# Second layer's attention: projections and output over units 0 to 2, v by halves, product over units 3 to 7

## The chip, the cores and the metric

The kernel runs on one core of a Trainium2 chip. Its time is device microseconds of one execution, and lower is better. TensorE (PE) multiplies matrices into PSUM, in this kernel VectorE (DVE) and ScalarE (ACT) read PSUM, GpSimd (POOL) works on SBUF alone, and SyncE (SP) issues the transfers (DMA). Each engine executes its own instructions in order; semaphores order engines against each other.

## What is computed

A model of two layers on an input of 4 sequences of 1024 tokens with 128 features. Each layer has an attention and a feed-forward part behind a modulated layer norm. The change lies in the second layer's attention, which is

```
q = (h @ Wq).reshape(b, s, 16, 64);  k, v alike
scores = einsum('bqhd,bkhd->bhqk', q, k) / 8 - 50 * causal
attn = softmax(scores, axis=-1)
out = einsum('bhqk,bkhd->bqhd', attn, v).reshape(b, s, 16 * 64)
x = x + gate * (out @ Wr)
```

Then follow two layers of local attention with an MLP each, which the change does not touch.

## The kernel before

The function attention1 handles 64 jobs, one for each sequence and head. Two jobs that follow each other, 2p and 2p + 1, are heads of one pair p, and their values v are computed together. A job has eight units; a unit is the scores of 128 queries against all 1024 keys. All engines loop over jobs J and units w, and what stands beside the scores is written out by hand for each unit. The index is a pipeline: while scores of job J are made, the product of job J - 1, the output of job J - 2 and the projections of job J + 1 are made too.

PSUM has eight banks. Two pairs of banks take the scores of two units in turn, so the scores of a unit wait for the exps of the unit before the last. The other four, the item banks, take everything else: all four take the product from its first to its last step, and before that q, k, v and the output.

One unit goes so. TensorE makes the scores in three rounds of high and low parts (L946). VectorE adds the mask and takes the row minimum (L1027). ScalarE makes the exponentials with their row sums (exps, L1057). VectorE turns the result by blocks (turn, L1033), for the product (L979), which has 16 steps in a job. ScalarE copies the product out of PSUM (take_out, L1080, to out_T); TensorE multiplies this by the output weights (output, L969, eight tiles); ScalarE copies it (take_output, L1087); GpSimd scales it and adds it to x (L930, L933).

q and k of the next job are projected (project, L954) to PSUM. ScalarE copies each out twice (split): rounded to the high part (L1063) and whole (L1066). GpSimd takes the difference as the low part (low, L910). Scores use two halves of 64 rows of the array, so the halves of q's two parts must also stand in the other rows: swap_halves has SyncE issue four transfers (L896). v of two heads is projected in one go in odd jobs (values, L962) and copied out (L1073); SyncE then spreads v of one job by 16 transfers (spread_values, L888).

SyncE's queue holds, for each job J in this order: load_output(J), two transfers; spread_values(J), which waits for v and for the product of job J - 2; swap_halves(J + 1). The scores of job J + 1 begin only when all four transfers of the swap have landed:

```python
if w == 0:
    pe.wait_ge(lo_done, 2 * (J + 1))
    pe.wait_ge(q_in[J % 2], 64 * (J // 2 + 1))
```

Before, TensorE's units hold beside the scores: 0 the output of job J - 2; 1 the q projection; 2 the k projection and in odd jobs all of v; 3 nothing; 4 to 7 four product steps each.

Of the kernel before, what the change touches and what calls it, by code (L numbers as in the profile page):

```python
# [17 lines left out]
P = 128  # L18
# [787 lines left out]
def attention1(nc, g, own):  # L806
# [10 lines left out]
    with ExitStack() as ctx:  # L817
# [23 lines left out]
        v_in = [sem(f"v_in{n}") for n in range(2)]  # L841
        w_out_done = sem("w_out_done")
        q_in = [sem(f"q_in{n}") for n in range(2)]
# [13 lines left out]

        Q_BANK, K_BANK, V_BANK = 3, 0, (1, 2)

        def split_bank(n):  # L860
            return item_bank((Q_BANK, K_BANK)[n])

# [8 lines left out]
        with nc.Block() as block:  # L871

            @block.sync
            def _(sp):
                def load_output(J):
                    head = J % HEADS
                    if J >= 2:
                        sp.wait_ge(w_out_done, J - 1)
                    for rows in HALVES:
                        sp.dma_start(w_raw[J % 2][rows, :], g.w1_out[head * HD:(head + 1) * HD, :]).then_inc(w_raw_in[J % 2], 16)  # L880

                def spread_values(J):
                    sp.wait_ge(v_done, J // 2 + 1)
                    if J >= 2:
                        sp.wait_ge(product_done, J - 1)
                    for a in range(4):
                        for c in range(4):
                            sp.dma_start(v_all[J % 2][32 * a:32 * a + 32, :, c, :], v_own[J // 2 % 2][32 * c:32 * c + 32, :, J % 2, :])\  # L888
                                .then_inc(v_in[J % 2], 16)

                def swap_halves(J):
                    sp.wait_ge(whole_done, 2 * J + 1)
                    sp.wait_ge(lo_done, 2 * J + 1)
                    for part in q_parts[J % 2]:
                        for c in range(2):
                            sp.dma_start(part[HALVES[1 - c], 1, :].bitcast(F32), part[HALVES[c], 0, :].bitcast(F32)).then_inc(q_in[J % 2], 16)  # L896

                swap_halves(0)
                for J in range(JOBS):
                    load_output(J)  # L900
                    spread_values(J)
                    if job(J + 1):
                        swap_halves(J + 1)

            @block.gpsimd
            def _(pool):
                def low(J):
                    for n in range(2):
                        pool.wait_ge(whole_done, 2 * J + n + 1)
                        pool.tensor_tensor(part_of(J, n, 1), whole[(2 * J + n) % 2][:], part_of(J, n, 0).bitcast(F32), ALU.subtract)\  # L910
                            .then_inc(lo_done, 1)

                def gate_output(J):
                    pool.wait_ge(w_raw_in[J % 2], 32 * (J // 2 + 1))
                    if J >= 2:
                        pool.wait_ge(y_mm, J - 1)
                    pool.tensor_tensor(w_out[J % 2][:], w_raw[J % 2][:], g.gate_rows[:, 1, 0, J // HEADS, :], ALU.mult)\
                        .then_inc(w_out_done, 1)

                low(0)  # L920
                for J in range(JOBS + 2):
                    if job(J + 1):
                        low(J + 1)
                    if job(J - 1):
                        gate_output(J - 1)
                    if job(J - 2):
                        pool.wait_ge(y_out, J - 1)
                        pool.wait_ge(inv_done, J - 1)
# [3 lines left out]
                        rows = g.x[:, (J - 2) // HEADS * TB:((J - 2) // HEADS + 1) * TB, :]  # L932
                        pool.tensor_tensor(rows, rows, y_own[:], ALU.add).then_inc(y_added, 1)  # L933

            @block.tensor
            def _(pe):
# [20 lines left out]

                def values(J):

                    head, tok = J % HEADS, J // HEADS * SEQ  # L960
                    for t in range(TB):
                        mm = pe.matmul(item_bank(V_BANK[t // 4])[:, t % 4 * P:(t % 4 + 1) * P], g.hT[:, tok + t * P:tok + (t + 1) * P],  # L962
                                       w_v[:, head // 2, :], start=True, stop=True)
                    mm.then_inc(v_mm, 1)

                def output(J):
                    pe.wait_ge(w_out_done, J + 1)
                    for t in range(TB):
                        mm = pe.matmul(item_bank(t // 4)[:, t % 4 * P:(t % 4 + 1) * P], out_T[:, t * P:(t + 1) * P], w_out[J % 2][:],  # L969
                                       start=True, stop=True)  # L970
                    mm.then_inc(y_mm, 1)

# [13 lines left out]
                for n in range(2):  # L986
                    project(0, n)
                values(0)
                for J in range(JOBS + 2):
                    for w in range(TB):  # L990
                        if job(J):
                            scores(J, w)
                        if w == 0:
                            if job(J - 2):
                                pe.wait_ge(out_taken, J - 1)
                                output(J - 2)
                            if J == 0:
                                pe.wait_ge(whole_done, 2)
                                pe.wait_ge(v_done, 1)
                        if w == 1 and job(J + 1):  # L1000
                            project(J + 1, 0)
                        if w == 2 and job(J + 1):
                            if job(J - 2):
                                pe.wait_ge(y_out, J - 1)
                            project(J + 1, 1)
                            if J % 2:
                                values(J + 1)
                        if w == 4 and job(J - 1):
                            if job(J + 1):
                                pe.wait_ge(whole_done, 2 * (J + 1) + 2)  # L1010
                                pe.wait_ge(v_done, (J + 1) // 2 + 1)
                            elif job(J - 2):
                                pe.wait_ge(y_out, J - 1)
                            pe.wait_ge(turned, TB * J)
                            pe.wait_ge(v_in[(J - 1) % 2], 256 * ((J - 1) // 2 + 1))
                        if w >= 4 and job(J - 1):
                            product(J - 1, range(4 * (w - 4), 4 * (w - 3)))

# [29 lines left out]
            def _(act):  # L1048
# [10 lines left out]

                def split(J, n):  # L1060
                    m = 2 * J + n
                    act.wait_ge(prep_mm, m + 1)
                    act.activation(part_of(J, n, 0), split_bank(n), ACT.Copy)  # L1063
                    if m >= 2:
                        act.wait_ge(lo_done, m - 1)
                    act.activation(whole[m % 2][:], split_bank(n), ACT.Copy).then_inc(whole_done, 1)  # L1066

                def values(J):
                    act.wait_ge(v_mm, J // 2 + 1)
                    if J >= 4:  # L1070
                        for n in range(2):
                            act.wait_ge(v_in[n], 256 * (J // 2 - 1))
                    act.activation(v_own[J // 2 % 2][:].rearrange("p t h d -> p (t h d)"), g.ps[:, 4 + V_BANK[0]:5 + V_BANK[1], :].rearrange(  # L1073
                        "p c n -> p (c n)"), ACT.Copy).then_inc(v_done, 1)

                def take_out(J):
                    act.wait_ge(product_done, J + 1)
                    if J:
                        act.wait_ge(y_mm, J)
                    act.activation(out_T[:].rearrange("p (t a i) -> p a t i", t=TB, a=4),  # L1080
                                   g.ps[:, 4:8, 0:8 * 32].rearrange("p a (t i) -> p a t i", t=TB), ACT.Copy).then_inc(out_taken, 1)

                def take_output(J):
                    act.wait_ge(y_mm, J + 1)
                    if J:
                        act.wait_ge(y_added, J)
                    act.activation(y_own[:].rearrange("p t d -> p (t d)"), g.ps[:, 4:6, :].rearrange("p c n -> p (c n)"), ACT.Copy)\  # L1087
                       .then_inc(y_out, 1)

                for n in range(2):  # L1090
                    split(0, n)
                values(0)
                for J in range(JOBS + 2):
                    for w in range(TB):
                        if w == 3 and job(J + 1):
                            split(J + 1, 1)
                            if J % 2:
                                values(J + 1)
                        if w == 7 and job(J - 1):
                            take_out(J - 1)  # L1100
                        if job(J):
                            exps(J, w)
                        if w == 0 and job(J - 2):
                            take_output(J - 2)
                        if w == 1 and job(J + 1):
                            split(J + 1, 0)

# [1196 lines left out]
```

## Time and profile before

| | us |
|---|---|
| median of 3 runs | 3637.06 |
| lowest, highest | 3632.12, 3645.89 |
| profiled execution, its own time | 3641.64 |
| its span, first to last instruction | 3639.9 |

The mean granted TensorE clock of the span is 0.935. In the profile a granted clock of 1.00 is the full speed of 2.4 GHz, 0.50 is 1.2 GHz. In the list of costliest groups the second layer's attention leads: its exps, minimum and turn each occur 512 times, 64 jobs of eight units, and lie between 1200 and 2550 us of the span. Rows in order of time give the start, the busy time, the engine, the line, and in brackets how long the engine was idle and what ended that. Matmuls overlap, so the start of the next group tells more than the end of the last.

### The profile page before, as it was taken

Reading aid. Unit: us, or ns where it says so; the run is one execution under the profiler, and the core shown is the slowest. Engines: PE = TensorE matmul, PEld = TensorE weight load, DVE = VectorE, ACT = ScalarE, POOL = GpSimd, SP = SyncE. Lnnn points to the kernel's source line nnn. Section 1 sums busy time; section 2 is a strip of 40 time slices with the busy share of each in tenths; the row PEclk is TensorE's granted clock in tenths of the full one; section 3 lists DMA queues with packets and bytes.
Section 4 is the critical chain, followed back from the end, with each engine's and each line's share of the span. In section 5 each row is a group of like instructions: output and inputs, shape, how many; then the busy total and the mean of one; then the engine's idle time right before and its main releaser. Section 6 shows DMA issues by size and latency. Waiting matters only on the chain. (4 is left out here: it accounts for less than half of the span.)

```text
span 3639.9 us, 90117 instructions
## 1 busy us (share of the span) xinstructions
PE 3221.7 (89%) x35144; PEld 2174.2 (60%) x35144; DVE 2738.3 (75%) x5830; ACT 2044.1 (56%) x4083; POOL 1177.4 (32%) x807
## 2 busy tenths in 40 slices
PE   5799999959998899999999999999499998798888
PEld 3455555536887466566556566565377773577763
DVE  4567777734556798888898898888478886587767
ACT  2255555643332666666666666666366664466654
POOL 0000000001000133333333333332488882587760
PEclk7689899978999899999999999999699999899999
DMA  2300000010000333333333333332000000000000
GB/s 100 104 18 26 20 19 27 10 42 1 0 0 17 72 83 77 82 82 77 82 82 76 81 84 76 82 84 68 30 2 2 0 0 30 1 2 2 2 7 23
DMA packets 332023, 152.10 MB, mean 42 GB/s; under 512 B 290579, under 2 KB 304539, under 8 KB 330972
## 3 DMA queue, kind: packets, MB, share of 16 engines
q1 hardware_dynamic: 331660, 147.01, 16.1%
q8 instruction: 258, 4.23, 0.5%
q14 instruction: 105, 0.86, 0.1%
HBM read 35.71 MB, written 10.53 MB: 13 GB/s over the span
## 5 line engine op out<-in xcount | busy, mean ns | idle before, releaser
L1057 ACT ACTIVATE a_probs<-ps,a_row_min 128x1024 f32<-128x1024 f32 x512 | 570.5, 1114 | 334.8 <-DVE a_row_min L1027 325.8
L1027 DVE CUSTOM_DVE_ANT_0 ps<-ps,a_later 128x1024 f32<-128x1024 f32 x512 | 623.9, 1219 | 156.4 <-PE ps L946 156.2
L1033 DVE STREAM_TRANSPOSE a_probs<-a_probs 128x1024 f32<-128x1024 f32 x512 | 635.3, 1241 | 1.6 <-ACT a_probs L1057 1.6
L946 PE MATMUL ps<-a_k_part,a_q_part 64*128 64x512 f32 x3072 | 490.9, 428 | 50.5 <-ACT a_probs L1057 47.8
L979 PE MATMUL ps<-a_probs,a_v_all 32*64 32x256 f32 x16384 | 507.9, 381 | 16.2 <-issue 15.0
L742 ACT ACTIVATE a_probs_T<-ps 128x512 f32<-128x512 f32 x576 | 312.6, 595 | 262.1 <-PE ps L596 221.2
L979 PEld LDWEIGHTS ps<-a_probs,a_v_all 32*64 32x64 f32 x16384 | 352.0, 131 | 153.8 <-issue 97.8
L946 PEld LDWEIGHTS ps<-a_k_part,a_q_part 64*128 64x128 f32 x3072 | 255.1, 187 | 280.3 <-issue 140.8
L910 POOL TENSOR_TENSOR a_q_part<-a_whole,a_q_part 128x512 fp32r<-128x512 f32 x64 | 81.6, 1275 | 825.5 <-ACT a_whole L1066 825.5
L684 DVE TENSOR_REDUCE a_maxima<-ps 128x1 f32<-128x512 f32 (+3 forms) x512 | 246.6, 503 | 134.5 <-PE ps L568 134.4
L1747 ACT ACTIVATE t_probs<-ps,t_minus_max,t_inv_norm 128x192 f32<-128x192 f32 x512 | 255.0, 508 | 67.5 <-DVE t_minus_max L1835 62.7
L1213 POOL TENSOR_TENSOR e_w_part<-e_w,e_w_part 128x512 fp32r<-128x512 f32 x8 | 9.9, 1264 | 718.8 <-ACT e_w_part L1229 718.8
L1828 DVE TENSOR_REDUCE t_row_max<-ps 128x4 f32<-128x768 f32 x128 | 122.0, 953 | 152.1 <-PE ps L1640 152.1
L688 DVE CUSTOM_DVE_ANT_0 ps<-ps,near_by_query 128x256 f32<-128x256 f32 (+1 forms) x576 | 208.3, 396 | 20.7 <-PE ps L568 20.7
L568 PE MATMUL ps<-a_k_rows,a_q_rows 24*128 24x512 f32 (+3 forms) x768 | 192.6, 443 | 31.0 <-DVE a_maxima L684 15.4
L568 PEld LDWEIGHTS ps<-a_k_rows,a_q_rows 24*128 24x128 f32 x768 | 92.5, 199 | 179.0 <-DVE a_maxima L684 80.4
L1570 POOL TENSOR_TENSOR t_inv_norm<-t_squared_norm,t_minus_half 128x16 f32<-128x16 f32 x68 | 198.1, 2913 | 1.2 <-DVE t_squared_norm L1824 1.2
L1334 ACT ACTIVATE e_silu<-ps,e_b 128x512 f32<-128x512 f32 x128 | 88.2, 689 | 192.9 <-PE ps L1313 192.9
L1313 PE MATMUL ps<-e_h_part,e_w_part 128*128 x768 | 192.9, 400 | 1.6 <-DVEq L1343 1.6
L1582 POOL TENSOR_TENSOR t_probs<-t_probs,t_inv_sum 128x768 f32<-128x768 f32 x128 | 187.9, 1468 | 19.3 <-DVE t_inv_sum L1840 19.3
L596 PE MATMUL ps<-near_by_key,ident_r 128*128 128x256 f32 (+1 forms) x1152 | 191.2, 304 | 0.0
L1622 PE MATMUL ps<-t_w_part,t_h_part 128*128 128x512 f32 x612 | 172.5, 430 | 20.9 <-POOL t_h_part L1553 7.5
(228 smaller groups left out, 6373.4 us busy)
## 6 DMA issues: line engine op xcount, KB each, us to landing
a_v_all<-a_v_own SPq DMA_DIRECT2D x1024, 64.0 KB, 2.1
a_q_part<-a_q_part SPq DMA_DIRECT2D x256, 128.0 KB, 2.5
qk_dram<-pj_part SPq DMA_DIRECT2D x16, 512.0 KB, 3.5
a_q_rows<-qk_dram SPq DMA_DIRECT2D x192, 32.0 KB
a_k_rows<-qk_dram SPq DMA_DIRECT2D x192, 32.0 KB
mirrored<-bias_dram SPq DMA_DIRECT2D x2, 2048.0 KB
a_w_raw<-in_w_out SPq DMA_DIRECT2D x128, 32.0 KB, 2.3
e_w<-in_w SPq DMA_DIRECT2D x3, 1024.0 KB
```

What stands on the lines that cost most here:

```text
L568: mm = pe.matmul(query_bank(slot)[:, col:col + nk * P], q_rows[G % 2][rows, tile * P:(tile + 1) * P], k_rows[G % 3][rows, k0 * P:(k0 + nk) ...
L684: last = dve.tensor_reduce(m[:, row, h:h + 1], bank[:, col:col + n], AX, ALU.max)
L688: last = dve.tensor_tensor_reduce(out=bank[:, col:col + n], in0=bank[:, col:col + n], in1=g.near_by_query[:, G % 4 * 4 + h, first:first + ...
L742: act.activation(probs_T[(q + s) % 2][:, h, :], key_bank(slot), ACT.Exp).then_inc(probs_done, 1)
L946: mm = pe.matmul(score_bank(k, c), q_tile(J, of_q, c, w), k_parts[J % 2][of_k][rows, :], start=(m == 0), stop=(m == 2), tile_position=(64 ...
L979: mm = pe.matmul(g.ps[cols, 4 + a, 0:8 * 32], v_all[J % 2][rows, b // 4, b % 4, :], probs[J % 2][rows, :, 32 * b:32 * b + 32], start=(s == ...
L1027: dve.tensor_tensor_reduce(out=two, in0=two, in1=later[:, at:at + SEQ], scale=1.0, scalar=3e38, op0=ALU.add, op1=ALU.min, accum_out=row_mi ...
L1033: dve.transpose(own, own).then_inc(turned, 1)
L1057: act.activation(probs[J % 2][:, w, :], two, ACT.Exp, bias=row_min[:, slot:slot + 1], scale=-1.0, accum_out=row_sum[:, J % 2, w:w + 1]).th ...
L1313: mm = pe.matmul(g.ps[:, 2 * n + i % 2, :], w_parts[n][of_w][:, e, m * P:(m + 1) * P], h_parts[of_h][:, ds(c * BANK, BANK)], start=(k == 0 ...
L1570: pool.tensor_tensor(inv_norm[:, t % 4, :], squared_norm[:], minus_half[:], ALU.pow).then_inc(inv_done, 1)
L1747: done = act.activation(probs[s][:, j, P - LWIN:], score_of(j), ACT.Exp, bias=minus_max[:, s, j % 2, j // 2:j // 2 + 1], scale=inv_norm[:, ...
```

## The change

TensorE's jobs are laid out anew. Unit 0 has the q projection and output tiles 0 and 1, unit 1 the k projection and output tiles 2 and 3, unit 2 half of v (four tiles) and output tiles 4 to 7; the product's 16 steps lie in units 3 to 7, by 3, 3, 3, 4 and 3. Half of v is computed in every job but the first: pair p's first half in job 2p - 1, its second in job 2p. Only pair 0 has both halves ahead of the loop. ScalarE copies q and k out of PSUM once each (take_whole, in unit 1 ahead of exps), and makes the high part from that copy in SBUF after exps of units 4 and 5 (high). It copies the output out in two halves, ahead of exps of units 1 and 2, and half of v ahead of exps of unit 2. GpSimd makes the low parts after the output's work in each job instead of ahead of it. The banks change: q and k have item banks 3 and 2, v bank 1, the output banks 0 and 3. SyncE's order stays; what its waits count changes. The diff without lines that only rename:

```diff
-        w_out_done = sem("w_out_done")
+        w_out_done, hi_done = sem("w_out_done"), sem("hi_done")
...
-        Q_BANK, K_BANK, V_BANK = 3, 0, (1, 2)
+        SPLIT_BANK, V_BANK, Y_BANK = (3, 2), 1, (0, 3)
 
         def split_bank(n):
-            return item_bank((Q_BANK, K_BANK)[n])
+            return item_bank(SPLIT_BANK[n])
+
+        COUNTS = (0, 0, 0, 3, 3, 3, 4, 3)
+
+        def steps_of(w):
+            return range(sum(COUNTS[:w]), sum(COUNTS[:w + 1]))
+
+        def half_of_v(J):
+            return (J + 1) // 2, (J + 1) % 2
+
+        def v_turn(J):
+            return 1 <= J and half_of_v(J)[0] < JOBS // 2
...
                 def spread_values(J):
-                    sp.wait_ge(v_done, J // 2 + 1)
+                    sp.wait_ge(v_done, 2 * (J // 2 + 1))
...
                 def swap_halves(J):
-                    sp.wait_ge(whole_done, 2 * J + 1)
+                    sp.wait_ge(hi_done, 2 * J + 1)
                     sp.wait_ge(lo_done, 2 * J + 1)
...
                 def low(J):
                     for n in range(2):
-                        pool.wait_ge(whole_done, 2 * J + n + 1)
+                        pool.wait_ge(hi_done, 2 * J + n + 1)
...
                 for J in range(JOBS + 2):
-                    if job(J + 1):
-                        low(J + 1)
                     if job(J - 1):
                         gate_output(J - 1)
...
+                    if job(J + 1):
+                        low(J + 1)
...
-                def values(J):
+                def values(pair, half, bank):
 
-                    head, tok = J % HEADS, J // HEADS * SEQ
-                    for t in range(TB):
+                    head, tok = 2 * pair % HEADS, 2 * pair // HEADS * SEQ + half * BANK
+                    for t in range(4):
...
-                def output(J):
-                    pe.wait_ge(w_out_done, J + 1)
-                    for t in range(TB):
+                def output(J, tiles):
+
+                    for t in tiles:
...
-                    mm.then_inc(y_mm, 1)
+                    if t % 4 == 3:
+                        mm.then_inc(y_mm, 1)
...
                         if w == 0:
                             if job(J - 2):
                                 pe.wait_ge(out_taken, J - 1)
-                                output(J - 2)
...
+                            if job(J + 1):
+                                project(J + 1, 0)
                             if job(J - 2):
-                                pe.wait_ge(y_out, J - 1)
-                            project(J + 1, 1)
-                            if J % 2:
-                                values(J + 1)
-                        if w == 4 and job(J - 1):
+                                pe.wait_ge(w_out_done, J - 1)
+                                output(J - 2, (0, 1))
+                        if w == 1:
+                            if job(J + 1):
+                                project(J + 1, 1)
+                            if job(J - 2):
+                                output(J - 2, (2, 3))
+                        if w == 2:
+                            if v_turn(J):
+                                values(*half_of_v(J), item_bank(V_BANK))
+                            if job(J - 2):
+                                if job(J + 1):
+                                    pe.wait_ge(whole_done, 2 * (J + 1) + 1)
+                                output(J - 2, (4, 5, 6, 7))
+                        if w == 3 and job(J - 1):
+                            pe.wait_ge(turned, TB * J)
+                            pe.wait_ge(v_in[(J - 1) % 2], 256 * ((J - 1) // 2 + 1))
                             if job(J + 1):
                                 pe.wait_ge(whole_done, 2 * (J + 1) + 2)
-                                pe.wait_ge(v_done, (J + 1) // 2 + 1)
-                            elif job(J - 2):
-                                pe.wait_ge(y_out, J - 1)
-                            pe.wait_ge(turned, TB * J)
-                            pe.wait_ge(v_in[(J - 1) % 2], 256 * ((J - 1) // 2 + 1))
-                        if w >= 4 and job(J - 1):
-                            product(J - 1, range(4 * (w - 4), 4 * (w - 3)))
+                            if v_turn(J):
+                                pe.wait_ge(v_done, J + 2)
+                            if job(J - 2):
+                                pe.wait_ge(y_out, 2 * (J - 1))
+                        if w >= 3 and job(J - 1):
+                            product(J - 1, steps_of(w))
...
-                def split(J, n):
+                def take_whole(J, n):
                     m = 2 * J + n
                     act.wait_ge(prep_mm, m + 1)
-                    act.activation(part_of(J, n, 0), split_bank(n), ACT.Copy)
                     if m >= 2:
                         act.wait_ge(lo_done, m - 1)
-                    act.activation(whole[m % 2][:], split_bank(n), ACT.Copy).then_inc(whole_done, 1)
...
+                    act.activation(whole[n][:], split_bank(n), ACT.Copy).then_inc(whole_done, 1)
+
+                def high(J, n):
+                    act.wait_ge(whole_done, 2 * J + n + 1)
+                    act.activation(part_of(J, n, 0), whole[n][:], ACT.Copy).then_inc(hi_done, 1)
+
+                def values(pair, half, bank):
+                    act.wait_ge(v_mm, 2 * pair + half + 1)
...
+                    act.activation(v_own[pair % 2][:, 4 * half:4 * half + 4].rearrange("p t h d -> p (t h d)"), bank, ACT.Copy)\
+                       .then_inc(v_done, 1)
...
+                def take_output(J, half):
+                    act.wait_ge(y_mm, 2 * J + half + 1)
+                    if J and half == 0:
                         act.wait_ge(y_added, J)
...
                 for J in range(JOBS + 2):
                     for w in range(TB):
-                        if w == 3 and job(J + 1):
-                            split(J + 1, 1)
-                            if J % 2:
-                                values(J + 1)
+                        if w == 1:
+                            for n in range(2) if job(J + 1) else ():
+                                take_whole(J + 1, n)
+                            if job(J - 2):
+                                take_output(J - 2, 0)
+                        if w == 2:
+                            if v_turn(J):
+                                values(*half_of_v(J), item_bank(V_BANK))
+                            if job(J - 2):
+                                take_output(J - 2, 1)
                         if w == 7 and job(J - 1):
                             take_out(J - 1)
                         if job(J):
                             exps(J, w)
-                        if w == 0 and job(J - 2):
-                            take_output(J - 2)
-                        if w == 1 and job(J + 1):
-                            split(J + 1, 0)
+                        if w in (4, 5) and job(J + 1):
+                            high(J + 1, w - 4)
```

## Rows read from the trace of the kernel before

**Rows 1.** Busy us by stretch: length, PE, PEld, DVE, ACT, POOL, granted clock, DMA.

```profile
1325.91:1346.47 20.56, 19.01 (x337) 11.54 (x330) 18.91 (x26) 13.42 (x22) 7.21 (x5) 1.00 0.36 83
1346.47:1367.99 21.52, 20.73 (x352) 13.67 (x344) 18.83 (x26) 14.34 (x23) 7.20 (x5) 1.00 0.33 78
```

**Rows 2.** TensorE in order of time: start, us, line; idle before it.

```profile
1335.16 0.97 PE L946 MATMUL ps<-a_k_part,a_q_part 64*128 64x512 f32 x6 [1.25 <-ACT a_probs L1057]
...
1347.72 2.05 PE L969 MATMUL ps<-a_w_out,a_out_T 128*128 128x128 f32 x16 [0.29 <-ACT a_out_T L1080]
...
1351.61 0.96 PE L946 MATMUL ps<-a_k_part,a_q_part 64*128 64x512 f32 x6
1352.50 1.08 PE L954 MATMUL ps<-hT,a_w_k 128*64 128x512 f32 x4
1353.51 2.05 PE L962 MATMUL ps<-a_w_v,hT 128*128 128x128 f32 x16
1355.49 1.67 PE L946 MATMUL ps<-a_k_part,a_q_part 64*128 64x512 f32 x12
1357.66 1.99 PE L979 MATMUL ps<-a_probs,a_v_all 32*64 32x256 f32 x64 [0.50 <-issue]
1359.57 0.97 PE L946 MATMUL ps<-a_k_part,a_q_part 64*128 64x512 f32 x6
```

**Rows 3.** Groups of instructions by line, 1300 to 2700 us: count, busy, mean ns.

```profile
L1027 DVE CUSTOM_DVE_ANT_0 ps<-ps,a_later 128x1024 f32<-128x1024 f32 x474 | 577.7, 1219 | 133.4 <-PE ps L946 133.3
L1057 ACT ACTIVATE a_probs<-ps,a_row_min 128x1024 f32<-128x1024 f32 x474 | 528.2, 1114 | 303.6 <-DVE a_row_min L1027 295.3
L979 PE MATMUL ps<-a_probs,a_v_all 32*64 32x256 f32 x15488 | 480.1, 381 | 15.7 <-issue 14.5 <-ACT a_y_own L1087 1.1
...
L1057 ACT ACTIVATION_READ_ACCUMULATOR a_probs<-ps,a_row_min 128x1 f32 x474 | 91.6, 193 | 0.0
...
L910 POOL TENSOR_TENSOR a_q_part<-a_whole,a_q_part 128x512 fp32r<-128x512 f32 x58 | 73.9, 1275 | 740.5 <-ACT a_whole L1066 740.5
L1066 ACT ACTIVATE a_whole<-ps 128x512 f32<-128x512 f32 x116 | 69.3, 598 | 0.0
L1027 DVE DVE_READ_ACCUMULATOR2_ANT a_row_min<- 128x1 f32 x474 | 65.6, 138 | 0.0
```

**Rows 4.** SyncE's issues in order of time, 1300 to 1800 us.

```profile
1304.61 11.26 SPq L888 DMA_DIRECT2D a_v_all<-a_v_own  x16
1315.96 3.34 SPq L896 DMA_DIRECT2D a_q_part<-a_q_part  x4
...
1337.29 2.47 SPq L896 DMA_DIRECT2D a_q_part<-a_q_part  x4
...
1346.68 10.48 SPq L888 DMA_DIRECT2D a_v_all<-a_v_own  x16
...
1430.85 11.74 SPq L888 DMA_DIRECT2D a_v_all<-a_v_own  x16
...
1767.87 10.49 SPq L888 DMA_DIRECT2D a_v_all<-a_v_own  x16
1778.46 3.99 SPq L896 DMA_DIRECT2D a_q_part<-a_q_part  x4
```

**Rows 5.** DMA issues by line: count, KB each, us from issue to landing.

```profile
a_q_part<-a_q_part SPq DMA_DIRECT2D x256, 128.0 KB, 2.5
```

**Rows 6.** TensorE in order of time, after two gaps and without one.

```profile
1200.52 2.93 PE L946 MATMUL ps<-a_k_part,a_q_part 64*128 64x512 f32 x12 [2.67 <-DMA a_q_part<-a_q_part]
1203.38 1.97 PE L954 MATMUL ps<-hT,a_w_q 128*64 128x512 f32 x4
...
3326.75 3.69 PE L1622 MATMUL ps<-t_w_part,t_h_part 128*128 128x512 f32 x9 [3.17 <-issue]
...
3409.28 2.32 PE L1622 MATMUL ps<-t_w_part,t_h_part 128*128 128x512 f32 x9
```

**Rows 7.** Busy time by stretch and granted clock, within the group at 3326.75.

```profile
3328.00:3330.00 2.00, 2.00 (x6) 1.58 (x6) 0.00 (x0) 0.00 (x0) 1.79 (x2) 0.56 0.00 0
```

More of the change, by code:

```diff
@@ L915, in gate_output @@
                     if J >= 2:
-                        pool.wait_ge(y_mm, J - 1)
+                        pool.wait_ge(y_mm, 2 * (J - 1))
                     pool.tensor_tensor(w_out[J % 2][:], w_raw[J % 2][:], g.gate_rows[:, 1, 0, J // HEADS, :], ALU.mult)\
@@ L926, in _ @@
                     if job(J - 2):
-                        pool.wait_ge(y_out, J - 1)
+                        pool.wait_ge(y_out, 2 * (J - 1))
                         pool.wait_ge(inv_done, J - 1)
@@ L956, in project @@
                     mm.then_inc(prep_mm, 1)
-                def values(J):
-                    head, tok = J % HEADS, J // HEADS * SEQ
-                    for t in range(TB):
-                        mm = pe.matmul(item_bank(V_BANK[t // 4])[:, t % 4 * P:(t % 4 + 1) * P], g.hT[:, tok + t * P:tok + (t + 1) * P],
-                                       w_v[:, head // 2, :], start=True, stop=True)
+                def values(pair, half, bank):
+                    head, tok = 2 * pair % HEADS, 2 * pair // HEADS * SEQ + half * BANK
+                    for t in range(4):
+                        mm = pe.matmul(bank[:, t * P:(t + 1) * P], g.hT[:, tok + t * P:tok + (t + 1) * P], w_v[:, head // 2, :],
+                                       start=True, stop=True)
                     mm.then_inc(v_mm, 1)
-                def output(J):
-                    pe.wait_ge(w_out_done, J + 1)
-                    for t in range(TB):
-                        mm = pe.matmul(item_bank(t // 4)[:, t % 4 * P:(t % 4 + 1) * P], out_T[:, t * P:(t + 1) * P], w_out[J % 2][:],
+                def output(J, tiles):
+                    for t in tiles:
+                        mm = pe.matmul(item_bank(Y_BANK[t // 4])[:, t % 4 * P:(t % 4 + 1) * P], out_T[:, t * P:(t + 1) * P], w_out[J % 2][:],
                                        start=True, stop=True)
-                    mm.then_inc(y_mm, 1)
+                    if t % 4 == 3:
+                        mm.then_inc(y_mm, 1)
                 def product(J, steps):
@@ L987, in _ @@
                     project(0, n)
-                values(0)
+                for half in range(2):
+                    values(0, half, item_bank(half))
                 for J in range(JOBS + 2):
@@ L995, in _ @@
                                 pe.wait_ge(out_taken, J - 1)
-                                output(J - 2)
                             if J == 0:
                                 pe.wait_ge(whole_done, 2)
-                                pe.wait_ge(v_done, 1)
-                        if w == 1 and job(J + 1):
-                            project(J + 1, 0)
-                        if w == 2 and job(J + 1):
+                                pe.wait_ge(v_done, 2)
+                            if job(J + 1):
+                                project(J + 1, 0)
@@ L1058, in exps @@
                                    accum_out=row_sum[:, J % 2, w:w + 1]).then_inc(probs_done, 1)
-                def split(J, n):
+                def take_whole(J, n):
                     m = 2 * J + n
                     act.wait_ge(prep_mm, m + 1)
-                    act.activation(part_of(J, n, 0), split_bank(n), ACT.Copy)
                     if m >= 2:
                         act.wait_ge(lo_done, m - 1)
-                    act.activation(whole[m % 2][:], split_bank(n), ACT.Copy).then_inc(whole_done, 1)
-                def values(J):
-                    act.wait_ge(v_mm, J // 2 + 1)
-                    if J >= 4:
+                    act.activation(whole[n][:], split_bank(n), ACT.Copy).then_inc(whole_done, 1)
[4 more added lines that the diff above has]
+                    act.wait_ge(v_mm, 2 * pair + half + 1)
+                    if pair >= 2 and half == 0:
                         for n in range(2):
-                            act.wait_ge(v_in[n], 256 * (J // 2 - 1))
-                    act.activation(v_own[J // 2 % 2][:].rearrange("p t h d -> p (t h d)"), g.ps[:, 4 + V_BANK[0]:5 + V_BANK[1], :].rearrange(
-                        "p c n -> p (c n)"), ACT.Copy).then_inc(v_done, 1)
+                            act.wait_ge(v_in[n], 256 * (pair - 1))
+                    act.activation(v_own[pair % 2][:, 4 * half:4 * half + 4].rearrange("p t h d -> p (t h d)"), bank, ACT.Copy)\
+                       .then_inc(v_done, 1)
                 def take_out(J):
@@ L1078, in take_out @@
                     if J:
-                        act.wait_ge(y_mm, J)
+                        act.wait_ge(y_mm, 2 * J)
                     act.activation(out_T[:].rearrange("p (t a i) -> p a t i", t=TB, a=4),
                                    g.ps[:, 4:8, 0:8 * 32].rearrange("p a (t i) -> p a t i", t=TB), ACT.Copy).then_inc(out_taken, 1)
-                def take_output(J):
-                    act.wait_ge(y_mm, J + 1)
-                    if J:
+                def take_output(J, half):
+                    act.wait_ge(y_mm, 2 * J + half + 1)
+                    if J and half == 0:
                         act.wait_ge(y_added, J)
-                    act.activation(y_own[:].rearrange("p t d -> p (t d)"), g.ps[:, 4:6, :].rearrange("p c n -> p (c n)"), ACT.Copy)\
-                       .then_inc(y_out, 1)
+                    act.activation(y_own[:, 4 * half:4 * half + 4, :].rearrange("p t d -> p (t d)"), item_bank(Y_BANK[half]),
+                                   ACT.Copy).then_inc(y_out, 1)
                 for n in range(2):
-                    split(0, n)
-                values(0)
+                    take_whole(0, n)
+                    high(0, n)
+                for half in range(2):
+                    values(0, half, item_bank(half))
                 for J in range(JOBS + 2):
                     for w in range(TB):
-                        if w == 3 and job(J + 1):
-                            split(J + 1, 1)
-                            if J % 2:
-                                values(J + 1)
+                        if w == 1:
[8 more added lines that the diff above has]
+                                take_output(J - 2, 1)
                         if w == 7 and job(J - 1):
@@ L1102, in _ @@
                             exps(J, w)
-                        if w == 0 and job(J - 2):
-                            take_output(J - 2)
-                        if w == 1 and job(J + 1):
-                            split(J + 1, 0)
+                        if w in (4, 5) and job(J + 1):
+                            high(J + 1, w - 4)
 def experts(nc, g):
```

## The prediction

> **What bounds the kernel now.** The second layer's attention runs 64 jobs of eight units, and I read it job by job. First the busy times over one even and one odd job [rows 1], each stretch from a job's first scores to the next job's: an even job takes 20.56 us, an odd one, which also computes values for two heads, 21.52 us, a pair 42.08 us. TensorE is busy 19.0 of 20.56 us and 20.7 of 21.52, VectorE 18.9 and 18.8, ScalarE 13.4 and 14.3, all at a granted clock of 1.00. So TensorE sets the time here, VectorE is less than 2 us behind.
>
> Then TensorE's order of time [rows 2]: look at the starts, since the ends overlap the next start. Scores to the next operation take 0.89 us (1351.61 to 1352.50), a projection 1.01 (1352.50 to 1353.51), eight tiles of values 1.98 (1353.51 to 1355.49), four product steps 1.91 (1357.66 to 1359.57), so scores with four steps 2.80. TensorE stands still in few places: 0.29 us per job before the output, while ScalarE copies out_T; 1.25 in even jobs before scores of unit 4, where VectorE has the lead; 0.50 in odd jobs before the product. That is 0.29 + 1.25 + 0.29 + 0.50 = 2.33 us of a pair, and no rearrangement can win more than this from TensorE.
>
> Last I read the queue that feeds the next job [rows 4]. SyncE issues 16 transfers that spread v (10.48 to 11.74 us to issue; mean of the 23 between the first and last row shown 10.9), then at once the four of swap_halves (2.47 to 3.99, mean 3.1). In the job from 1346.47 the spread starts at 0.2 us. A swap at the end of such a spread, with its first issue 11.3 us into the job, has its last issue near 13.8 and lands 2.5 us later [rows 5], at 16.3. The next job's first scores wait for it, at 20.5 or later. This slack of some 4 us is hidden cover.
>
> **The change, part by part.** I count from a job's first scores (t = 0).
>
> *TensorE's units.* The amount of work stays: output 8 tiles, two projections, 4 instead of 8 or 0 tiles of values, 16 product steps. Only borders are added. A product step is 16 matmul records; 64 records span 1.99 us [rows 2], one lasts 0.38 [rows 3], so a step is (1.99 - 0.38) / 63 x 16 = 0.41. Three steps cost 1.91 - 0.41 = 1.50, and scores with them 2.39. The new units are then 0: 0.89 + 1.01 + 0.50 (two output tiles, a quarter of 1.98) = 2.40; 1: the same; 2: 0.89 + 0.99 + 0.99 = 2.87; 3, 4, 5, 7: 2.39 each; 6: 2.80. Their starts are 0, 2.40, 4.80, 7.67, 10.06, 12.45, 14.84, 17.64, and the end is 20.03. The wait for out_T stays, now before the q projection, since its bank is one of the product's: 20.03 + 0.29 = 20.3 if the job before ended without a stall. VectorE needs 18.9 us per job [rows 1], so it does not bind. Were this all, a pair would fall from 42.08 to 40.6.
>
> *Does another engine hold these units?* ScalarE copies each of q and k once from PSUM, 0.6 us [rows 3], and rounds them to the high part from SBUF later, as many instructions as before. Now exps(1) stands behind both copies and behind the output's first half. The k projection ends near 4.4, the output tiles near 4.9; the half copy ends at 5.5, exps(1) (1.11 + 0.19, its read-out) at 6.8. Scores of unit 3 need it at 7.67: 0.9 to spare. The v half's matmuls end at 6.9, its copy at 7.5; the second output half arrives at 7.7, is out at 8.4, and exps(2) ends at 9.7; scores of unit 4 need it at 10.06: 0.36 to spare. The product of unit 3 needs the output out at 8.56, and has it at 8.4. All of this is hidden, but thinly; if a copy came 0.5 us later, unit 4 would wait. GpSimd is busy 7.2 us of a job [rows 1], of which two low parts are 2.5; the rest, at most 4.7, starts at 8.4 with the output and is done by 13.1. I cost it at nothing.
>
> *Low part of q.* Scores of unit 4 end at 11.0; minimum with its read-out 1.36 at most, from 11.2; exps(4) from 12.6 to 13.9; the high part of q 0.6, to 14.5; GpSimd's low part 1.27 [rows 3], to 15.9. Before, q was rounded in unit 2. The low part of k follows at 18.2, before 20.0. So swap_halves can start at 15.9. Its last issue comes 3.1 - 0.6 = 2.5 later, at 18.4, and lands at 20.9: 0.9 us after TensorE could begin the next job. With the shortest and longest issues of the rows the landing is 20.3 or 21.8, a stall of 0.3 to 1.8.
>
> *The spread of v.* This is the part that costs. half_of_v gives pair p its first half in job 2p - 1 and its second in job 2p itself, in unit 2. spread_values(2p) now waits for both halves, so in an even job SyncE stands until the copy of 7.5 instead of starting at 0.2. Behind it in SyncE's queue stands swap_halves of the next job: 7.6 + 10.9 + 0.1 = 18.6 for its first issue, 21.1 for its last, 23.6 landed. TensorE's next job could begin at 20.0, so it waits 3.6 us. Shortest rows: 7.6 + 10.5 + 0.1 + 1.9 + 2.5 = 22.6, a stall of 2.6. Longest: 7.6 + 11.7 + 0.1 + 3.4 + 2.5 = 25.3, a stall of 5.3. In an odd job v is ready and the spread starts as soon as SyncE is free, so only the 0.9 is left. A stall also swallows the 0.29 for out_T. The product's own wait for v in unit 3 of the next job is far from late: the spread has landed near 21.
>
> *The clock.* While TensorE stands 3.6 us, does its clock hold? In this stage a 1.25 us gap leaves it at 1.00 [rows 1, 2]. In the local attention a gap of 3.17 us after dense work ends with nine matmuls in 3.69 us, which take 2.32 elsewhere [rows 6], and the granted clock is 0.56 [rows 7], about the lower level of 1.2 GHz. That is 1.4 us lost. At this stage's own start, a 2.67 us wait for the swap is followed by two scores in 2.93 (1.67 in [rows 2]) and a projection in 1.97 (1.08): 2.15 us lost. The bounds are 0 and 2.15; I take 1.4, from the row nearest in kind (dense work, then one gap). The odd stall of 0.9 is below the 1.25 that did nothing. A rule of the Trainium skill speaks on whether this repeats (TensorE: Matmul & The Clock Gate, section "HAM oscillation — how this bites in real kernels"): a loop whose every pass waits on a transfer lost its clock in every pass. By it all 31 passes pay and the sum is the one below; if a gap were forgiven whenever, as at 1.25, the clock holds, it would be 43 us less.
>
> *Sum.* A pair: (20.0 + 3.6) + (20.0 + 0.9) + 1.4 = 45.9, against 42.08: + 3.8 us. Even jobs 2 to 62 wait in this way, 31 pairs: + 118. The profiled execution took 3641.6 us in all (span 3639.9), so 3760. It lies 4.6 us above the median of the three runs, which is little beside this.
>
> **The rivals.**
>
> *B, the clock holds.* The stalls come, TensorE does not slow down: pair 44.5, + 2.4, x 31 = + 75, 3717. For it: 1.25 us gaps do nothing. Against it: both rows of longer gaps.
>
> *C, the transfers are hidden after all, and the kernel is faster.* Then the balance pays: 2 x 20.3 = 40.6, - 1.4 a pair, - 45 us, 3597. It decides if the spread can be issued in 20.0 - 7.6 - 0.1 - 2.5 - 2.5 = 7.3 us, 0.46 each. All 23 spreads need 0.65 or more each, so this needs the v half far earlier than my walk has it, by 3.6 us.
>
> *D, ScalarE's order.* The 0.36 us before unit 4 is missed as well, because exps stand behind copies that wait for TensorE. At 1 us a job, 62 jobs: 3760 + 62 = 3822. For it: two copies now wait for matmuls of their own unit. Against it: part of any such lateness would be caught up, VectorE having 1 us per job.
>
> *E, no change.* Shortest issues and no loss of clock: 20.0 + 2.6 + 20.0 + 0.3 = 42.9, + 25 us, and a little earlier copy of v brings this to nothing.
>
> **How the numbers follow.** The forecast with the clock lost 0.56 (own range 3725 to 3800), B 0.23, D 0.10, C 0.07, E 0.04. About 0.5% (18 us) is what a measurement of this kernel can tell from no change. Faster is C, 0.07; within 0.5% E, 0.04; slower the rest, 0.89. All bounds together reach from 3667 to 3641.6 + 31 x (40 + 5.3 + 1.8 + 2.15 - 42.08) = 3864; averaged over 31 pairs the ends are unlikely. 3685 to 3820 holds the forecast, nearly all of B and half of D.
>
> **What the profile would show.** Right: before the first scores of odd jobs TensorE idles about 3.6 us with the q swap's transfer named as what ended it, some 140 us with the 0.9 of even jobs; SyncE's spread starts near 7.6 us in even jobs and directly after the swap in odd ones; matmuls after the long gap last about twice as long, the stage's granted clock falls below 1.00; product groups of 48 records. Wrong: the swap lands before the last product of a job; or the idle time before scores is put down to exps (D). The forecast fails most simply if v's second half is out much before 7.5, or if issues get shorter when SyncE starts later.

## The result and the profile after

| | before | after |
|---|---|---|
| median, us | 3641.47 (4 runs) | 3825.15 (4 runs) |
| lowest, highest | 3632.12, 3646.16 | 3823.19, 3838.05 |
| ratio, 95% interval | | 1.0515 (1.0482 to 1.0549) |
| span of the profiled execution | 3639.9 | 3821.5 |

Between the medians the change is slower by 184 us, 5.0%; the ratio in the table is that of the means. The forecast was slower by 118 us, 3760, with a range to 3820. The direction and the place were as forecast, the size was not: the time lies 5 us beyond the range.

Busy time by stretch after the change, over one even and the following odd job, from first scores to first scores, and over 200 us (columns as in [rows 1]):

```profile
1526.56:1551.75 25.19, 20.36 (x336) 12.47 (x337) 19.25 (x26) 15.75 (x27) 7.29 (x5) 1.00 0.29 67
1551.75:1573.57 21.82, 21.82 (x337) 12.90 (x338) 17.98 (x25) 12.13 (x21) 7.28 (x5) 0.92 0.33 77
...
1500.00:1700.00 200.00, 172.49 (x2698) 103.24 (x2698) 153.86 (x201) 115.04 (x194) 58.21 (x40) 0.94 0.31 72
```

The even job takes 25.19 us where 20.56 stood in [rows 1], but TensorE is busy in 20.36 of them only. The odd job has no gap, yet its TensorE work, which is now the same as that of an even job, takes 21.82 us at a granted clock of 0.92. Both halves of the loss stand in these two rows: a gap, and a clock that falls after it.

TensorE in order of time after the change (columns as in [rows 2]):

```profile
1266.22 1.65 PE L959 MATMUL ps<-a_k_part,a_q_part 64*128 64x512 f32 x6 [3.52 <-issue]
...
1526.56 0.98 PE L959 MATMUL ps<-a_k_part,a_q_part 64*128 64x512 f32 x6 [0.73 <-issue]
...
1528.48 0.71 PE L982 MATMUL ps<-a_w_out,a_out_T 128*128 128x128 f32 x4
1529.12 0.97 PE L959 MATMUL ps<-a_k_part,a_q_part 64*128 64x512 f32 x6
...
1545.37 1.55 PE L993 MATMUL ps<-a_probs,a_v_all 32*64 32x256 f32 x48
1551.75 1.43 PE L959 MATMUL ps<-a_k_part,a_q_part 64*128 64x512 f32 x6 [4.83 <-issue]
1553.11 1.97 PE L967 MATMUL ps<-hT,a_w_q 128*64 128x512 f32 x4
1555.01 0.91 PE L982 MATMUL ps<-a_w_out,a_out_T 128*128 128x128 f32 x4
1555.85 0.96 PE L959 MATMUL ps<-a_k_part,a_q_part 64*128 64x512 f32 x6
...
1573.57 0.96 PE L959 MATMUL ps<-a_k_part,a_q_part 64*128 64x512 f32 x6
1574.82 1.08 PE L967 MATMUL ps<-hT,a_w_q 128*64 128x512 f32 x4 [0.29 <-ACT a_out_T L1107]
...
2701.22 0.96 PE L959 MATMUL ps<-a_k_part,a_q_part 64*128 64x512 f32 x6 [3.67 <-issue]
```

The product ends near 1546.9, and the next scores begin at 1551.75. The row puts its 4.83 us down to "issue", not to the transfer: TensorE's waits for the low part and for the swap stand ahead of the same instruction, and the row doesn't name the one that ended last. The transfers do: by the landing times in the trace, the last of the swap's four lands 0.09 us before the first scores in all 31 odd jobs from job 3 on, while q's low part is ready some 16 us into the job. From the first to the last of these long gaps there are 30 pairs in 1435.0 us, 47.83 us a pair against 42.08. In all 31 gaps sum to 134 us, 4.3 each. After 26 of them the six score matmuls last 1.39 to 1.65 us instead of 0.96, and unit 0 takes 4.10 us here (1551.75 to 1555.85) instead of 2.56 (1526.56 to 1529.12). After the other five the slow matmuls come later in the unit: in all 30 of these jobs that still have a projection, unit 0 takes 3.9 us or more.

SyncE's issues after the change, against [rows 4]:

```profile
1534.38 12.94 SPq L901 DMA_DIRECT2D a_v_all<-a_v_own  x16
1547.42 2.47 SPq L909 DMA_DIRECT2D a_q_part<-a_q_part  x4
...
1551.30 10.74 SPq L901 DMA_DIRECT2D a_v_all<-a_v_own  x16
1569.28 2.44 SPq L909 DMA_DIRECT2D a_q_part<-a_q_part  x4
```

In the even job the spread of v starts 7.8 us after the first scores (7.6 forecast; 7.9 on average over the 31 jobs), ends 12.94 later, and the swap's first issue comes at 20.9, when TensorE has already finished. The scores begin 4.33 us after it. In the odd job the spread starts before the first scores and ends in time, so only q's low part decides when the swap goes.

### The profile page after: what moved, and what is told of

Read it like the earlier page. It is cut to its first block and busy times, and to the rows that moved or that the text cites. A ratio compares the mean times of both kernels' runs of the same rounds, so it can differ in the third digit from the quotient of the medians.

```text
span 3821.5 us, 90278 instructions
## 1 busy us (share of the span) xinstructions
PE 3312.8 (87%) x35144; PEld 2190.2 (57%) x35144; DVE 2759.8 (72%) x5830; ACT 2067.7 (54%) x4179; POOL 1181.7 (31%) x807
## 5 line engine op out<-in xcount | busy, mean ns | idle before, releaser
L959 PE MATMUL ps<-a_k_part,a_q_part 64*128 64x512 f32 x3072 | 520.1, 444 | 164.3 <-issue 153.4
L993 PE MATMUL ps<-a_probs,a_v_all 32*64 32x256 f32 x16384 | 522.8, 382 | 0.8 <-ACT a_y_own L1114 0.8
L959 PEld LDWEIGHTS ps<-a_k_part,a_q_part 64*128 64x128 f32 x3072 | 266.9, 195 | 342.3 <-issue 285.1
L993 PEld LDWEIGHTS ps<-a_probs,a_v_all 32*64 32x64 f32 x16384 | 335.3, 131 | 159.5 <-issue 92.8
L941 POOL TENSOR_TENSOR a_y_own<-a_y_own,a_inv_sum 128x1024 f32<-128x1024 f32 x64 | 121.4, 1898 | 878.8 <-ACT a_y_own L1114 878.8
L982 PEld LDWEIGHTS ps<-a_w_out,a_out_T 128*128 128x128 f32 x1024 | 139.7, 205 | 127.4 <-issue 124.1
```

Of the source, the lines that this page charges most:

```text
L959: mm = pe.matmul(score_bank(k, c), q_tile(J, of_q, c, w), k_parts[J % 2][of_k][rows, :], start=(m == 0), stop=(m == 2), tile_position=(64 ...
L993: mm = pe.matmul(g.ps[cols, 4 + a, 0:8 * 32], v_all[J % 2][rows, b // 4, b % 4, :], probs[J % 2][rows, :, 32 * b:32 * b + 32], start=(s == ...
```

## The experiments

**The second half of v one job earlier.** The halves of pair p move to jobs 2p - 2 and 2p - 1; TensorE's and ScalarE's order stays that of the change.

```diff
 def half_of_v(J):
-    return (J + 1) // 2, (J + 1) % 2
+    return J // 2 + 1, J % 2
 def v_turn(J):
-    return 1 <= J and half_of_v(J)[0] < JOBS // 2
+    return 0 <= J and half_of_v(J)[0] < JOBS // 2
...
-    pe.wait_ge(v_done, J + 2)
+    pe.wait_ge(v_done, J + 3)
```

> The changed kernel with each half of v computed one job earlier (pair p in jobs 2p - 2 and 2p - 1), nothing else. If the late spread of v, which holds the swap of q's halves in SyncE's queue, costs the time: every spread starts as in the kernel before, the gaps of 4.3 us before the scores of odd jobs go, only a gap below 1.5 us stays since q's low part is ready near 16.3 us of a job; a pair takes 41.2 to 42.5 us and the whole 3610 to 3655 us. If the new order of TensorE's and ScalarE's work costs the time by itself: it stays above 3750 us.

Measured 3648.04 us, ratio to the kernel before 1.0015 (0.9989 to 1.0040). The long gaps are gone and the granted clock is 1.00. SyncE's spread starts at most 0.2 us after the first scores, and a short gap is left, 0.7 us on average; some are longer than the 1.5 expected, the longest 2.2:

```profile
1526.28 10.76 SPq L901 DMA_DIRECT2D a_v_all<-a_v_own  x16
...
1526.74 0.96 PE L959 MATMUL ps<-a_k_part,a_q_part 64*128 64x512 f32 x6 [1.56 <-issue]
```

Three lines thus give back all that the change lost; the order of TensorE's and ScalarE's work does not cost it.

**The same, with the high parts after exps of units 3 and 4.**

```diff
-    if w in (4, 5) and job(J + 1):
-        high(J + 1, w - 4)
+    if w in (3, 4) and job(J + 1):
+        high(J + 1, w - 3)
```

> As the one above, and q and k are rounded to their high parts after exps of units 3 and 4 instead of 4 and 5, so that q's low part is ready some 2 us earlier. If only SyncE's queue and q's low part held the next job's scores: no gap before the first scores but the 0.29 us for out_T, a job takes 20.6 us (20.3 of TensorE and 0.29), a pair 41.2, and the whole 3605 to 3625 us, faster than the kernel before. If ScalarE's order holds TensorE in units 3 and 4: gaps put down to exps appear there and it is no faster than 3640 us.

Measured 3620.77 us, ratio 0.9932 (0.9905 to 0.9960): faster than before by 0.7%. One of its jobs, and TensorE's only gap in it:

```profile
1509.53:1530.18 20.65, 20.36 (x344) 12.41 (x337) 18.90 (x28) 14.26 (x24) 7.25 (x5) 1.00 0.36 82
```

```profile
1531.44 1.08 PE L967 MATMUL ps<-hT,a_w_q 128*64 128x512 f32 x4 [0.29 <-ACT a_out_T L1107]
```

20.65 us a job is 41.3 a pair, 0.8 under the 42.08 of before; 32 pairs give 25 us, and 25.7 were measured (3646.44 to 3620.77). The new order does what its balance promises once the transfers are out of the way. No gap is put down to exps in the steady jobs, so ScalarE's thin margins held.

**The kernel before, with the spread made late.** Nothing of the change but a wait of the same lateness:

```diff
 sp.wait_ge(v_done, J // 2 + 1)
+if J >= 2 and J % 2 == 0:
+    sp.wait_ge(scores_done, TB * J + 4)
```

> The kernel before with one wait added: in even jobs from job 2 on, SyncE begins the spread of v only when the scores of unit 3 are made, some 8 us into the job; TensorE's and ScalarE's order stay as before. If the late spread alone costs the time: the swap lands near 8.1 + 11.5 to 12.5 + 0.1 + 4.3 = 24 to 25 us into a job of 20.56 us, a gap of 3.5 to 4.5 us in 31 jobs and 1.4 to 1.8 us of slower clock after each, 3640 + 31 x (4.9 to 6.3) = 3790 to 3835 us. If the new order costs it: 3640 us as before.

Measured 3823.7 us, ratio 1.0488 (1.0438 to 1.0539), as slow as the change itself. Its rows show the same picture: spread, swap, and TensorE's gap.

```profile
1546.58 12.28 SPq L890 DMA_DIRECT2D a_v_all<-a_v_own  x16
...
1558.96 2.48 SPq L898 DMA_DIRECT2D a_q_part<-a_q_part  x4
...
1563.30 1.14 PE L948 MATMUL ps<-a_k_part,a_q_part 64*128 64x512 f32 x6 [4.18 <-issue]
1564.36 3.45 PE L971 MATMUL ps<-a_w_out,a_out_T 128*128 128x128 f32 x16
```

The late spread alone is enough. The eight output tiles that follow the gap take 3.45 us, against 2.05 in [rows 2].

**The same wait, half as late.** The wait above with `TB * J + 2` in place of `TB * J + 4`, the scores of unit 1.

> The kernel before with one wait added: in even jobs from job 2 on the spread of v begins only when the scores of unit 1 are made, some 4.2 us into the job, half as late as with the scores of unit 3. If the delay is hidden up to the slack that the next job's first scores leave (some 4 us): the swap lands near 4.3 + 11 to 11.7 + 0.1 + 4.3 = 19.7 to 20.4 us into a job of 20.56 us, no long gap, 3635 to 3660 us. If each microsecond of delay costs in proportion: half of what the later wait cost, some 3730 us.

Measured 3647.31 us, ratio 0.9997 (0.9969 to 1.0025): no cost that the times show. SyncE in the even job whose first scores are at 1745.85, then in the one of 1830.50, with the scores that follow it:

```profile
1750.13 11.31 SPq L890 DMA_DIRECT2D a_v_all<-a_v_own  x16
1761.54 3.07 SPq L898 DMA_DIRECT2D a_q_part<-a_q_part  x4
...
1834.77 11.80 SPq L890 DMA_DIRECT2D a_v_all<-a_v_own  x16
1846.67 3.67 SPq L898 DMA_DIRECT2D a_q_part<-a_q_part  x4
...
1852.28 0.97 PE L948 MATMUL ps<-a_k_part,a_q_part 64*128 64x512 f32 x6 [1.15 <-issue]
```

The spread starts 4.3 us into the job, 4.1 later than before. In the first job the swap starts at 15.7 us and lands in time; in the second it does not quite. Of the 31 odd jobs of this trace 22 wait, 0.2 to 2.2 us, 0.56 on average over all: the delay just uses up the cover. The later wait starts the spread at 8.1, 3.8 us later still, and its gaps are 3.7 us longer (4.2 on average). So the first 4 us of delay are nearly free, and each further us makes the gap about one us longer, the slower clock after it not counted. Nothing else differs between the two kernels.

**Work for TensorE in the gap.** The changed kernel with four matmuls that nothing uses, ahead of an odd job's wait for the swap. The waits for the low parts and for the bank's exps stand ahead of them:

```diff
 if w == 0:
     pe.wait_ge(lo_done, 2 * (J + 1))
-    pe.wait_ge(q_in[J % 2], 64 * (J // 2 + 1))
 if k >= 2:
     pe.wait_ge(probs_done, k - 1)
+if w == 0:
+    if J % 2 and J >= 3:
+        for n in range(4):
+            pe.matmul(score_bank(k, 0), g.ident[:], g.hT[:, 0:BANK], start=True, stop=True)
+    pe.wait_ge(q_in[J % 2], 64 * (J // 2 + 1))
```

> The changed kernel; in odd jobs from job 3 on, four matmuls of 512 columns (some 3.4 us) are added between the wait for the low parts and the wait for the swap, written to the score bank that the following scores overwrite. They fill most of the long gap and change no result. If the falling clock is a cost of its own: the granted clock stays at 1.00, the first units after the gap take 0.89 + 1.01 + 0.64 us instead of 1.58 + 1.90 + 0.86, 1.8 us less a pair, 3825 - 31 x 1.8 = 3769 us (3755 to 3785). If the gaps alone are the cost: 3820 to 3830 us, or more where the matmuls outlast the gap.

Measured 3765.65 us, ratio 1.0332 (1.0276 to 1.0388): 59.5 us less than the change, 1.9 us for each of 31 pairs, though TensorE does more work. The clock and two of the gaps:

```profile
1700.00:1900.00 200.00, 192.78 (x2956) 114.67 (x2948) 167.84 (x220) 125.12 (x211) 62.47 (x42) 1.00 0.31 71
```

```profile
1537.30 3.70 PE L959 MATMUL ps<-hT,ident 128*128 128x512 f32 x8
1540.93 0.96 PE L963 MATMUL ps<-a_k_part,a_q_part 64*128 64x512 f32 x6
...
1727.57 0.97 PE L963 MATMUL ps<-a_k_part,a_q_part 64*128 64x512 f32 x6 [1.63 <-DMA a_q_part<-a_q_part]
1728.46 1.08 PE L971 MATMUL ps<-hT,a_w_q 128*64 128x512 f32 x4
```

The wait is as long as before, but the scores after it take 0.96 us. On average over the two traces an even job with the wait behind it takes 24.8 us in both, the odd job after it 20.9 instead of 23.0, 2.1 us less. So a third of the loss was not the waiting but the slow TensorE after it. And with matmuls between the two waits the row now names what was waited for: the transfer of q's parts.

**The high parts earlier, alone.** The changed kernel with the second experiment's edit only, one profiled execution.

> The changed kernel with only the high parts earlier (after exps of units 3 and 4), v by halves as in the change. If the short gaps come from q's late low part and the long ones from SyncE's queue: the gaps of some 0.8 us before the scores of even jobs go, giving way to the 0.29 us for out_T or nothing, the 31 long gaps of 4.3 us stay, 3805 to 3825 us. If the low part held both: the long ones shrink too, below 3 us.

3812.7 us. The short gaps give way to the 0.29 for out_T, the 31 long ones stay, 4.2 us on average:

```profile
1512.26 1.65 PE L959 MATMUL ps<-a_k_part,a_q_part 64*128 64x512 f32 x6 [4.69 <-issue]
...
1536.11 1.08 PE L967 MATMUL ps<-hT,a_w_q 128*64 128x512 f32 x4 [0.29 <-ACT a_out_T L1107]
```

The two gaps have separate causes: q's low part made the short gaps, SyncE's queue the long ones.

**The product in four units.** The second experiment with `COUNTS = (0, 0, 0, 4, 4, 4, 4, 0)`.

> The kernel with v and the high parts earlier, and the product's 16 steps in units 3 to 6 by four each instead of 3, 3, 3, 4, 3 in units 3 to 7. If TensorE's borders bound that version: units 0 to 2 take 7.7 us, four units 2.8 each, the last 0.9, 19.8 us, no wait for out_T since the product ends a unit earlier, and a wait of up to 0.3 us for exps before the next job's first scores; 19.8 to 20.2 us a job instead of 20.65, 3575 to 3595 us. If VectorE's lead is what the short last unit costs: gaps of over 0.5 us put down to exps appear before the scores of unit 7 or 0, 20.6 us a job or more, 3615 us or more.

Measured 3610.54 us, ratio 0.9894 (0.9855 to 0.9933), the fastest here, but short of the 3575 to 3595 expected. A job takes 20.39 us (1910.90 to 1931.29), not 19.8 to 20.2:

```profile
1910.90 1.99 PE L959 MATMUL ps<-a_k_part,a_q_part 64*128 64x512 f32 x12
1912.82 1.08 PE L967 MATMUL ps<-hT,a_w_q 128*64 128x512 f32 x4
1913.83 0.71 PE L982 MATMUL ps<-a_w_out,a_out_T 128*128 128x128 f32 x4
1914.64 0.96 PE L959 MATMUL ps<-a_k_part,a_q_part 64*128 64x512 f32 x6
...
1931.29 2.06 PE L959 MATMUL ps<-a_k_part,a_q_part 64*128 64x512 f32 x12
```

The wait for out_T is gone, as expected. Two pieces were reckoned too cheap: two output tiles cost 0.64 us and not 0.50, twice a job, and units 7 and 0 together wait some 0.3 us for exps. The ratios of this and the second experiment, each to runs of the kernel before beside it, have intervals that overlap, so that step is likely but not shown by time; by the rows it is 0.26 us a job.

## Why the prediction missed

*The balance of units.* Right but for one term. Scores with three steps take 2.38 us (2.39 forecast), unit 2 2.88 (2.87). But units 0 and 1 take 2.56 instead of 2.40, since two output tiles alone cost 0.64, not a quarter of eight tiles' 1.98; a price from a long group did not hold for a short one. Why the two are dearer was not tried. TensorE's job is 20.29 us instead of 20.03, 0.5 a pair.

*ScalarE and GpSimd.* Right. No gap of TensorE in the steady jobs is put down to exps; rival D did not come.

*Low part of q.* Right: in even jobs it is ready at 16.1 us on average, forecast 15.9; in odd jobs at 18.0, since the slow clock stretches their first units. Before 19 of 31 even jobs stand short gaps of 0.3 to 2.0 us, where 0.3 to 1.8 was given; over all 31 they come to 0.6, where 0.9 was taken.

*The spread of v.* This is the first failed step. Place, cause and start were right (7.9 on average for 7.6), but 10.9 us for its issue was a mean over spreads that ran from 0 to 11 us of a job. Begun at 7.9, the 31 late spreads of the trace take 11.0 to 14.3 us, mean 12.2; the 31 in the kernel before with the late wait take 12.1. My longest row, 11.74, was no bound for the new place. The late spread runs beside the product; that this is what lengthens it was not tried. The swap behind it was faster than forecast (4.5 us from first issue to scores instead of 5.0). The long gap came out at 4.3 us instead of 3.6.

*The clock.* The second failed step. I took 1.4 us a pair, from a row of another stage; filling the gap with work shows 1.9 by the medians and 2.1 by the odd jobs of the traces. The row from this stage's own start, 2.15, was nearer; there and here the work after the gap is scores and a projection. The rule of the Trainium skill that I cited (TensorE: Matmul & The Clock Gate, section "HAM oscillation — how this bites in real kernels"), that each pass pays, agrees with the trace: in each of the 30 passes with a full unit 0 this unit takes 3.9 to 4.6 us instead of 2.56.

Together a pair lost 0.5 us (units), 0.7 (long gap) and 0.7 (clock) more than forecast and 0.3 less (short gap), 1.6 of the 1.9 between 45.9 and 47.83; the rest is not broken down. 31 pairs make 50 us of the 65 that lie between 3760 and 3825. The three larger terms erred to the same side, and the range had let them average out.

*The rivals.* B, the clock holds, is refuted by the granted clock of 0.92 after the gap and by the filled gap. C is what the second experiment brings about, not this change: 3597 was its time, 3620.77 came, with the 0.26 us a job of the tiles making 17 us of the difference. E did not come.

*The signs.* TensorE's idle time before scores (153 us under "issue" in the whole trace, some 140 forecast), SyncE's late start and the product groups of 48 records are there. The transfer as the named releaser is not there; it appears only with the matmuls put ahead of the wait for it, and the landing times show it without them.

## What to carry to other kernels

When work moves later in a loop, first list what stands behind it in each queue it feeds, with the time at which the last of these is needed: here 7.7 us of delay met some 4 us of slack, and only the delay beyond that cost time. Price a moved transfer by rows taken beside the work it will now run with, not by its mean at the old place. A gap of some us on TensorE has a second price in the work after it, which is best taken from the same kind of work.

## What was not expected of the hardware

Some issues of SyncE take 1.2 to 2.4 us, 1.6 on average, instead of 0.6. One such in the changed kernel, and the transfers from 1539.5 to 1541.6 by kind (packets, MB, share of 16 engines):

```profile
1539.70 1.78 SPq L901 DMA_DIRECT2D a_v_all<-a_v_own  x1
```

```profile
q1 hardware_dynamic: 532, 0.13, 27.6%
q8 instruction: 1, 0.02, 4.4%
```

A transfer of instructions falls into it. Counted over the attention in both traces, all 76 issues of over 1.2 us after the change, and all 71 before, have such a transfer of 16 KB starting within 0.35 us of their own start. During a late spread 2.1 such transfers start on average, during a spread of the kernel before 0.5; a late spread has 1.6 of the long issues, one of the kernel before 0.4 (12.2 and 10.9 us against 10.48 for one without). That the transfers cause the long issues was not tried, so it stays open why the late spread is longer. The Trainium skill says that the cost of fetching a next 16 KiB of instructions is mostly hidden (Runtime: NRT & Kernel Launch, section "Instruction fetch mechanics"). No run here measures what a fetch costs the engine that fetches; what the traces show is that long issues of SyncE coincide with such transfers, which matters where SyncE's queue bounds the kernel.
